# Making a layer's normalised rows on GpSimd instead of VectorE in a fused three-layer graph attention kernel

**Profiler page.** One profiled execution on the slowest core, in us unless ns is written; L12 is line 12 of the kernel. 1 busy time (PEld: TensorE's weight loads), 2 busy tenths in 40 slices (PEclk: granted clock), 3 DMA queues, 4 the chain that ended last, 5 costly groups with the idle time before them and its releaser, 6 DMA issues.

```text
span 698.3 us, 16516 instructions
## 1 busy us (share of the span) xinstructions
PE 596.5 (85%) x6515; PEld 568.2 (81%) x6515; DVE 609.8 (87%) x1437; ACT 511.6 (73%) x911; POOL 91.2 (13%) x87
## 2 busy tenths in 40 slices
PE   3528789888698877988999999989889999999975
PEld 2417779888697876978999999978879999999965
DVE  5998999999999988799799999988898877987672
ACT  4468969979897898656867696798657777576860
POOL 5121210221303111110010122110010000000000
PEclk9999999999999998999999999999989999999998
DMA  9875798977687600001000000000000000000000
GB/s 314 271 294 214 246 366 307 333 284 276 269 337 289 263 1 17 1 1 32 17 13 5 17 17 16 2 4 15 2 24 9 24 24 24 2 24 25 9 1 16
DMA packets 16199, 76.96 MB, mean 110 GB/s; under 512 B 3002, under 2 KB 4346, under 8 KB 7930
## 3 DMA queue, kind: packets, MB, share of 16 engines
q1 hardware_dynamic: 11776, 69.34, 26.4%
q10 hardware_dynamic: 4346, 6.56, 3.4%
HBM read 74.79 MB, written 1.10 MB: 109 GB/s over the span
## 4 chain that ended last, share of the span: by engine, by line
PE 51%; DVE 27%; ACT 8%; issue 7%; POOL 3%; DMA 2%; SPq 1%; DVEq 0%; ACTq 0%; POOLq 0%
PE ps L508 48%; ACT signs L737 7%; DVE room L1306 3%; DVE room L1286 2%; DVE S L1196 2%; DVE oddbits L929 2%; POOL small L624 2%; PE ps L465 2%; DVE mask L929 2%; DVE yf L1023 1%; DVE hn L1244 1%; DVE yf L1017 1%; DVE num L1210 1%; DVE S L1201 1%; DVE mask L941 1%
## 5 line engine op out<-in xcount | busy, mean ns | idle before, releaser
L737 ACT ACTIVATE signs<-U,vc 128x512 int8<-128x512 f32 x672 | 421.3, 710 | 15.8 <-PE ps L465 6.2
L508 PE MATMUL ps<-Y,room 128*128 128x195 bf16 x4096 | 374.7, 252 | 43.7 <-DVE room L1286 34.8
L508 PEld LDWEIGHTS ps<-Y,room 128*128 128x128 fp8e4 x4096 | 357.8, 99 | 55.9 <-issue 39.1
L1306 DVE SCALAR_TENSOR_TENSOR room<-mask,signs 128x512 uint32<-128x512 uint32 x182 | 129.2, 710 | 28.2 <-issue 16.0
L1286 DVE SCALAR_TENSOR_TENSOR room<-mask,room 128x512 uint32<-128x512 uint32 x182 | 127.7, 702 | 1.1
L508 PE MATMUL ps<-room 128*128 128x195 bf16 x1024 | 94.9, 251 | 8.8 <-DVE room L1032 3.4
L508 PEld LDWEIGHTS ps<-room 128*128 128x128 fp8e4 x1024 | 89.3, 99 | 11.2 <-issue 6.1
L508 PE MATMUL ps<-Yodd,room 128*128 128x195 bf16 x1024 | 90.4, 247 | 2.2 <-DVE room L1286 2.1
L508 PEld LDWEIGHTS ps<-Yodd,room 128*128 128x128 fp8e4 x1024 | 87.3, 97 | 3.5 <-DVE room L1286 2.5
L1196 DVE TENSOR_REDUCE S<-ps 128x260 f32<-128x780 f32 (+1 forms) x54 | 44.9, 874 | 20.8 <-PE ps L508 20.7
L1141 DVE TENSOR_SCALAR signs<-U,nvc 128x512 uint8<-128x512 f32 x96 | 47.6, 495 | 0.0
(11 more groups left out here) (131 smaller groups left out, 413.4 us busy)
## 6 DMA issues: line engine op xcount, KB each, us to landing
room<-adj_dram SPq DMA_DIRECT2D x64, 1024.0 KB, 6.9
U<-u_rows_dram ACTq DMA_DIRECT2D x24, 256.0 KB, 3.2
X<-x_dram SPq DMA_DIRECT2D x4, 256.0 KB, 5.1
out_dram<-X SPq DMA_DIRECT2D x7, 128.0 KB, 3.0
out_dram<-X SPq DMA_DIRECT2D x2, 64.0 KB, 1.6
rhs<-mlp_w_dram ACTq DMA_DIRECT2D x2, 48.0 KB, 4.8
rhs<-w_dram SPq DMA_DIRECT2D x2, 48.0 KB, 4.9
signs<-wT_dram ACTq DMA_DIRECT2D x1, 48.0 KB, 3.8
```

What stands on the lines that cost most here:

```text
L508: last = pe.matmul(bank(u, i)[:, k * PARTS * E1:(k + 1) * PARTS * E1], weights(s, which, jj, i), yhat(layer, j, k), start=(j == 0 and k == ...
L737: last = act.activation(s8[:, jj * BW:(jj + 1) * BW], urow(layer, pair, u), ACT.Sign, bias=vc[:, layer % 2, j:j + 1])
L1306: dve.scalar_tensor_tensor(out=slot(s, 0), in0=edges(pair, g), scalar=bit, in1=signs[:, g % TSLOTS, :], op0=ALU.bitwise_and, op1=ALU.bitwi ...
```

**Starting point.**

| what | before |
|---|---|
| median of 3 runs | 699.33 us (699.23 to 699.68) |
| profiled execution, its own time | 700.19 us |
| its span | 698.3 us |
| VectorE (DVE) busy | 609.8 us, 87% |
| TensorE (PE) busy | 596.5 us, 85% |
| ScalarE (ACT) busy | 511.6 us, 73% |
| GpSimd (POOL) busy | 91.2 us, 13% |
| chain that ended last | PE 51%, DVE 27%, ACT 8%, issue 7%, POOL 3% |

**Reference program.**

```python
h = maximum(layernorm(x), 0)
x = x + softmax(where(adj > 0, leaky_relu(a_src_i + a_dst_j), -1e9)) @ wh + bias      # layer 0
h = maximum(layernorm(x), 0)        # the rows in question: norm of layer 0's result
for i in range(2):                  # layers 1 and 2
    h = 0.2 * h0 + 0.8 * elu(softmax(masked scores of h) @ (h @ W[i]))
x = x + concat(h0, h1, h2) @ mlp_w + mlp_b
```

**Change tried.** In layer 0, for whole blocks, GpSimd makes the normalised rows right after the factor that it already makes, in four operations of 128 x 64. VectorE's `next_h` then only derives `H` from them, at position 22 (unit 7) instead of 16. The last block, which goes in two halves, stays as it was, and so do layers 1 and 2.

```diff
-SPREAD_FROM, NEXT_H_AT = 3 * 1 + 2, 3 * 5 + 1
+SPREAD_FROM, NEXT_H_AT, KEEP_H_AT = 3 * 1 + 2, 3 * 5 + 1, 3 * 7 + 1
...
                         if layer == 0 and g == FACTOR_AT and not (first and not u):
                             row_rstd(*before(pair, u))
+                            normalised(*before(pair, u))
+
+                def normalised(pair, u):
+
+                    e = epi(0, pair, u)
+                    pool.wait_ge(turned, e - 1)
+                    pool.wait_ge(rstd_ready, QUARTERS + nth(pair, u) + 1)
+                    for i in range(BT):
+                        last = pool.tensor_scalar(hn[:, u, i, :], tiles(X, pair, u)[:, i, :], mv[:, i, 0:1], small[:, 2, i:i + 1],
+                                                  ALU.subtract, ALU.mult)
+                    last.then_inc(h_ready, 1)
...
-                    dve.wait_ge(turned, epi(layer, pair, u, half) - (back(half) - 1))
+                    if half is not None or layer:
+                        dve.wait_ge(turned, epi(layer, pair, u, half) - (back(half) - 1))
                     if layer == 0:
-                        dve.wait_ge(rstd_ready, QUARTERS + n + 1)
-                        for i in range(BT)[t]:
-                            last = dve.tensor_scalar(hn[:, buf(u, half), i, :], tiles(X, pair, u)[:, i, :], mv[:, i, 0:1], small[:, 2, i:i + 1],
-                                                     ALU.subtract, ALU.mult)
-                        last.then_inc(h_ready, 1)
+                        if half is not None:
+                            dve.wait_ge(rstd_ready, QUARTERS + n + 1)
+                            for i in range(BT)[t]:
+                                last = dve.tensor_scalar(hn[:, buf(u, half), i, :], tiles(X, pair, u)[:, i, :], mv[:, i, 0:1], small[:, 2, i:i + 1],
+                                                         ALU.subtract, ALU.mult)
+                            last.then_inc(h_ready, 1)
                         dve.wait_ge(h_ready, epi(0, pair, u, half) + 1)
...
-                        if at == NEXT_H_AT:
+                        if at == (NEXT_H_AT if layer else KEEP_H_AT):
                             next_h(*before(pair, u))
```

**Outcome.** Change in run time: +2.0%.

The change makes the kernel slower: 713.01 us (median of 6 runs, 710.97 to 717.58) against 699.5 us, ratio 1.0195 with a 95% interval of 1.017 to 1.0219. The profiled execution has a span of 712.6 us, 14.3 us more than before, although VectorE is busy 605.9 us instead of 609.8.

The account below looks back on a forecast made before the run. The prediction took VectorE to bound the middle of layer 0. Six blocks of about 1 us net, 6 us off 699.33, gave 693.3 us, with a range of 689.5 to 698.0 us.

Parts of the forecast that it names:

- the price of GpSimd's rows: In layer 0, GpSimd's four row operations on 64 columns were estimated at 1.5 to 2.5 us per block.
- The slowing of VectorE: In layer 0, GpSimd's added operations would slow VectorE by perhaps 0.3 to 0.6 us per block.
- TensorE catches up: Ahead of layer 0's transposes TensorE waits up to 1 us more, recovered within the block: 2.9 us per unit against VectorE's 3 to 4.
- VectorE's `H` would find its rows long there: In layer 0, deriving H stays on VectorE but two units later, when its rows are already finished.
- The saving: Four row operations per block leave VectorE in seven blocks of layer 0: 1.0 to 1.5 us each, 7 to 10 in all.
- VectorE alone sets the pace: Mid layer 0, VectorE bounds the time: busy 25.32 of 26.00 us in one block's window, other windows alike until near 250 us.
- The way to end slower: GpSimd's rows over 4 us, late transposes, seven blocks each losing about 0.5 us: 703 us; chance of slower 0.08.

**Why the prediction was wrong.**

The forecast was 693.3 us against 699.33; measured were 713.01.

**The main cause.** The rows reach TensorE's transposes late, since VectorE's instructions hold GpSimd's up. GpSimd's four operations took 6.14 and 6.15 us in the first two blocks, where VectorE had taken about 1 us. TensorE stood 5.2 us in each ahead of the transposes, ScalarE 10.7 and 5.2 us for its copy of them, and VectorE 3.1 and 2.2 us ahead of the masks that need the signs which ScalarE makes after that copy. Of the 14.3 us lost between the profiled executions, 10.7 fall on these two blocks. That lateness is enough was shown without GpSimd: with VectorE making the rows about as late, the kernel took 716.91 us against 699.21. That the added operations cost little in themselves was shown the other way: with VectorE making the rows in time and GpSimd making them again for nobody, 702.02 us. Part of what lateness costs can lie in TensorE's clock: the unit behind the late transposes ran at 0.71 and 0.52 of full speed in these blocks. How much that carries was not measured apart.

**The step that failed first: the price of GpSimd's rows.** The prediction estimated 1.5 to 2.5 us for the four, from another GpSimd operation (a product of 2 x 260 columns) that took 2.53 us. That was the price with room to run: 2.27 us when VectorE was made to stand still for the rows, 2.40 in the last of the seven blocks. Between VectorE's back-to-back instructions it was 2.96 to 6.15. The prediction had seen the two engines disturb each other, but took only one direction of it: it counted 0.3 to 0.6 us per block on VectorE and nothing on GpSimd. In the changed kernel VectorE's mask operations kept 0.68 us beside the rows of the first block and GpSimd paid. The slowing of VectorE was about as foreseen: its busy time fell by 3.9 us (609.8 to 605.9), and by 6.4 us (to 603.4) where the four operations were left out altogether, so about 2.5 us over seven blocks against 2 to 4 foreseen.

**The step after it: TensorE catches up.** The prediction let TensorE wait up to 1 us more and make it good within the block, at 2.9 us for a unit. The wait grew from 0.32 to 5.21 us in the first block, and the unit behind it took 4.04 us, in the second block 5.35. And TensorE was not the only one behind: ScalarE stands at the same point of its own program and makes the next block's signs only afterwards. It had already stood 5.16 us there before the change, a row that the prediction did not use. The prediction also held that VectorE's `H` would find its rows long there; VectorE stood 1.04 and 0.49 us for them in the first two blocks.

**The saving: about right in size, wrong in place.** The prediction took 1.0 to 1.5 us per block, 7 to 10 us in all, off VectorE, and let the kernel follow. That VectorE alone sets the pace, read from its 25.32 busy us of 26.00, held only in the first two blocks. With the four operations left out altogether the kernel took 697.17 us, not about 690: from the third block on VectorE then waits 1.2 us, before it joins two blocks' adjacency bits, for a conversion that ScalarE makes late, because ScalarE had stood 4.81 us ahead of a cast for the next layer that waits for a VectorE operation (`rest`). With that cast one unit later the same omission took 10.8 us off (697.55 to 686.73 us), a little above the 7 to 10 us of the forecast. So even with rows that cost nothing, this change would have brought about 2 us in the place where it was made, which the noise does not separate from none.

**The way to end slower** that the prediction named (rows over 4 us, late transposes) was the right one, but its price, 703 us, was too low by 10. It expected the next block's row sums to wait for TensorE; they waited 1.4 us in all from 95 to 285 us, while masks waited 10.8 us for signs.

**What to carry to other kernels.**

An engine that is busy 97% can still have little to gain: follow the work that it feeds until it comes back to it, here VectorE's `rest` operation, ScalarE's cast and conversion, VectorE's joining of the bits. Before work is moved to a helper engine, price it beside the instructions that will run at that time, not from a row where it had room, and ask who stands in line for its result: an engine with a fixed order passes the delay on to work that does not need the result. With nobody waiting for them GpSimd's operations cost 2.8 us here; with TensorE waiting for them the kernel lost 13.5, the saving on VectorE already deducted.

**What the runs showed of the hardware that was not expected.**

One GpSimd operation of 128 x 64 took 0.58 us with VectorE idle and up to 3.37 us beside VectorE's running instructions. The loss fell nearly all on GpSimd: with the rows made a second time for nobody its four took up to 8.31 us, and in that block VectorE's 0.68 us operations 0.69 to 0.72. Making VectorE stand 19.0 us in all for GpSimd's rows made the changed kernel 4.9 us faster.

TensorE came back slower from its long waits. After 5.2 us without work its next unit took 4.04 us in the first block and 5.35 in the second, against 2.90 before:

```profile
141.01 5.35 PE L508 MATMUL ps<-Y,room 128*128 128x195 bf16 x32
```

The granted clock over those two units was 0.71 (109.6 to 113.7 us) and 0.52 (141.0 to 146.3 us) of full speed (2.4 GHz; the other level is 1.2), where before it was 1.00 over the same units. In the fourth block, after 5.57 us without work, the unit took 5.04 us at 0.55. ScalarE's copy of the projection comes right behind these units and stood 1.48, 2.77 and 2.46 us. In the kernel before the fourth block's unit had already taken 4.52 us, at 0.64, after 2.49 us without work. So the lower clock can carry up to about 4 us of the 14.3, an estimate from what the three units took longer than before (1.14, 2.45 and 0.52). No run measured it apart: with VectorE making the rows late the clock fell as well, to 0.50 from 172.5 to 176.5 us.
